# Seven orders changed in a five-stage kernel, and fourteen filling products at two phase boundaries

## The edit

In attention, ScalarE normalises the tiles of the sequence after next one place earlier, and at the opening it copies the queries of sequence 0 before it normalises sequence 1. At the end of the light phase the last hidden product goes to another bank, and the ranks and chosen rows of sequence 1 are worked out there and no longer at the start of the heavy phase. In the heavy phase the ranks are spread after a down product, and the low part of a gelu goes ahead of the chosen rows. The first layer norm of the hawk phase is made in the last body of the heavy phase, its turn comes before an up product, and the norm of its second sequence moves from GpSimd to ScalarE. The scalars of that norm lie in other buffers and are split four and four sequences. `keep_clock` issues products whose result no one reads: eight at the end of a light phase, two and four around the first turn of a heavy phase.

```diff
+def keep_clock(nc, g, bank, count):
+
+    for _ in range(count):
+        nc.tensor.matmul(bank[:, :], g.ones[:, :], g.w1_h[:, 0, 0:N], start=True, stop=True, skip_group_check=True)
...
 # attention_phase, ScalarE
                 split_pi(b)
-                for t in range(1, T):
-                    if more:
-                        keys_values(b + 1, (t,))
+                for t in range(T):
                     if far:
-                        norm(b + 2, (t - 1,))
+                        norm(b + 2, (t,))
+                    if more and 0 < t + 1 < T - 1:
+                        keys_values(b + 1, (t + 1,))
+                if more:
+                    keys_values(b + 1, (T - 1,))
                 if far:
-                    norm(b + 2, (T - 1,))
                     split_x(b + 2)
...
-            norm(1)
             queries(0)
-            keys_values(0, range(T))
+            for t in range(T):
+                keys_values(0, (t,))
+                norm(1, (t,))
...
 # light_phase, TensorE (ScalarE's gelu reads the same bank)
-                if b > 0:
+                if b == B - 1:
+                    pe.wait_ge(s.f_lt, 2 * n - 2)
+                elif b > 0:
                     pe.wait_ge(s.f_gfull, n)
-                product(nc, hid[:, :], [...
+                product(nc, (out[0] if b == B - 1 else hid)[:, :], [...
...
             down(B - 1, 1)
+            spread_ranks(nc, pe, f, 1, rank_rows, s, g, kept)
+            pe.wait_ge(s.f_gfull, n0 + B - 1)
+            keep_clock(nc, g, hid, 8)
...
 # light_phase, VectorE
             chosen_rows(nc, v, f, 0, 0, rank_rows, s, g, kept)
+            v.wait_ge(r.r_next, 16 * (f + 1))
+            for t in range(T):
+                rank(nc, v, f, 1, t, kept.keys[:, 1, :], s, g, kept)
+            coefficients(nc, v, f, 1, s, g, kept)
+            chosen_rows(nc, v, f, 1, 1, rank_rows, s, g, kept)
...
 # heavy_phase, TensorE (turn_normed holds the transposes that stood behind the bodies)
                 if more:
                     turn(b + 1, 1 - par)
+                if hawk_ln is not None and not more:
+                    turn_normed()
                 up(b, par, 2)
+                down(b, par, 0)
                 if more2:
                     spread_ranks(nc, pe, f, b + 2, rank_rows, s, g, kept)
-                down(b, par, 0)
                 up(b, par, 3)
                 down(b, par, 1)

+            keep_clock(nc, g, acc[1], 2)
             turn(0, 0)
-            spread_ranks(nc, pe, f, 1, rank_rows, s, g, kept)
+            keep_clock(nc, g, acc[1], 4)
...
 # heavy_phase, ScalarE, behind the bodies (the high parts of the turned rows move into the last body)
+                act.wait_ge(sh.h_tp, KC)
+                for t in range(T):
+                    nc.scalar.activation(hawk_x.xn[:, t, :], g.x[:, T + t, :], ACT.Identity, bias=...,
+                                         scale=...).then_inc(sh.h_xn, 1)
...
 # heavy_phase, VectorE
                 if more:
                     lo_gathered(b + 1, 1 - par)
+                lo_gelu(b, 2)
                 if more2:
                     chosen_rows(nc, v, f, b + 2, par, rank_rows, s, g, kept)
-                lo_gelu(b, 2)
...
-            v.wait_ge(r.r_next, 16 * (f + 1))
-            ranks(1, range(T))
-            coefficients(nc, v, f, 1, s, g, kept)
             lo_gathered(0, 0)
-            chosen_rows(nc, v, f, 1, 1, rank_rows, s, g, kept)
...
 # heavy_phase, GpSimd: hawk_norm(0) moves from behind the bodies to the start of the last body
+                if hawk_ln is not None and not more:
+                    pool.wait_ge(sh.h_ln3, 1)
+                    hawk_norm(nc, pool, 0, g, hawk_x.xn, hawk_ln, sh)
...
 # hawk_phase, GpSimd
             scatter_rows(nc, pool, B - 1, B - 1, last_output(w), token_rows, ffn, g)
-            pool.wait_ge(s.h_tp, KC)
-            hawk_norm(nc, pool, 1, g, w.xn, ln, s)
```

More of the change, by code:

```diff
@@ L185, in build @@
             hawk_x = cut(shared["light"][:, :, :].rearrange("p t c -> p (t c)"), xi=(KH, N), hs=(KH, N), al=(KH, N), sf=(KH, N), pad=(KH, N + TAPS),
-                         xp=(1, C), ve=(1, B * T), sd=(1, B * T), r0=(1, B * T), rstd=(1, B * T), nb=(1, B * T))
+                         xp=(1, C))
             hawk_x.update(cut(shared["keys"][:, :, :].rearrange("p b n -> p (b n)"), gg=(2 * KH, N), xn=(T, C)))
@@ L189, in build @@
             hawk_x["xt_h"], hawk_x["xt_l"] = [shared[n][:, :].rearrange("p (k n) -> p k n", k=KC) for n in ("rows_h", "rows_l")]
-            for part in "xp ve sd r0 rstd nb".split():
-                hawk_x[part] = hawk_x[part][:, 0, :]
-            hawk_ln = named(**{n: hawk_x.pop(n) for n in "ve sd r0 rstd nb".split()})
+            hawk_x["xp"] = hawk_x["xp"][:, 0, :]
+            hawk_ln = named(rstd=g.rr, nb=g.nb, ve=g.score, **tensor_dict(opening, nc, "hl_", dict(sd=([P, B * T], F32), r0=([P, B * T], F32))))
             routed_ffn(nc, g, s, 0, key_rows, token_rows, None, shared, hawk_ln, named(**hawk_x))
@@ L816, in up @@
                 pe.wait_ge(s.f_ylo, KC * (n + 1))
-                if b > 0:
+                if b == B - 1:
+                    pe.wait_ge(s.f_lt, 2 * n - 2)
+                elif b > 0:
                     pe.wait_ge(s.f_gfull, n)
-                product(nc, hid[:, :], [(g.w1_h[:, k, ls], g.w1_l[:, k, ls], yt_h[j][:, k, :], yt_l[j][:, k, :])
+                product(nc, (out[0] if b == B - 1 else hid)[:, :], [(g.w1_h[:, k, ls], g.w1_l[:, k, ls], yt_h[j][:, k, :], yt_l[j][:, k, :])
                                            for k in range(KC)]).then_inc(s.f_h, 1)
@@ L897, in gelu @@
                     act.wait_ge(s.f_out, n - 1)
-                nc.scalar.activation(gh[:, j, :], hid[:, :], ACT.Gelu, bias=g.b1[:, UNITS - 1:UNITS])
-                nc.scalar.activation(w.gf[:, j, :], hid[:, :], ACT.Gelu, bias=g.b1[:, UNITS - 1:UNITS]).then_inc(s.f_gfull, 1)
+                whole = out[0] if b == B - 1 else hid
+                nc.scalar.activation(gh[:, j, :], whole[:, :], ACT.Gelu, bias=g.b1[:, UNITS - 1:UNITS])
+                nc.scalar.activation(w.gf[:, j, :], whole[:, :], ACT.Gelu, bias=g.b1[:, UNITS - 1:UNITS]).then_inc(s.f_gfull, 1)
             def take(b):
@@ L1247, in down, with turn_normed @@
                 mm.then_inc(s.b_dn, 1)
+            def turn_normed():
+                pe.wait_ge(s.b_ygl, n0 + B)
+                pe.wait_ge(s.b_num, IDX_STEPS * (n0 + B))
+                pe.wait_ge(sh.h_xn, T)
+                for k in range(KC):
+                    for t in range(T):
+                        mm = nc.tensor.transpose((yg, rank_rows)[k][:, t * P:(t + 1) * P], hawk_x.xn[:, t, k * P:(k + 1) * P], g.ident[:, :])
+                    mm.then_inc(sh.h_tp, 1)
             def body(b, par, prev2, prev, more, more2):
@@ L1280, in _ @@
             else:
[L1281 to L1287, removed]
                 down(B - 1, 1, 3)
@@ L1314, in body @@
                 gelu(b, 1)
-                if hawk_ln is not None and not more:
-                    hawk_root(nc, act, 0, g, hawk_ln, sh.h_ln3, sh.h_sd3)
                 if prev:
@@ L1320, in body @@
                     hi_gathered(b + 1, 1 - par)
+                if hawk_ln is not None and more and not more2:
+                    hawk_root(nc, act, 0, g, hawk_ln, sh.h_ln3, sh.h_sd3)
+                if hawk_ln is not None and not more:
+                    for k in range(KC):
+                        act.wait_ge(sh.h_tp, k + 1)
+                        nc.scalar.activation(hawk_x.xt_h[:, k, :], (yg, rank_rows)[k][:, :], ACT.Copy).then_inc(sh.h_xhi, 1)
                 gelu(b, 2)
@@ L1326, in _ @@
             if hawk_ln is not None:
-                for k in range(KC):
-                    act.wait_ge(sh.h_tp, k + 1)
-                    nc.scalar.activation(hawk_x.xt_h[:, k, :], (yg, rank_rows)[k][:, :], ACT.Copy).then_inc(sh.h_xhi, 1)
+                act.wait_ge(sh.h_tp, KC)
+                for t in range(T):
+                    nc.scalar.activation(hawk_x.xn[:, t, :], g.x[:, T + t, :], ACT.Identity, bias=hawk_ln.nb[:, T + t:T + t + 1],
+                                         scale=hawk_ln.rstd[:, T + t:T + t + 1]).then_inc(sh.h_xn, 1)
                 act.wait_ge(s.b_dn, PAIRS * (n0 + B))
@@ L1363, in body @@
             def body(b, par, prev2, prev, more, more2):
-                if hawk_ln is not None and not more:
-                    v.wait_ge(s.b_join, B)
+                if hawk_ln is not None and more and not more2:
                     hawk_variances(nc, v, 0, g, hawk_ln, sh.h_ln3)
@@ L1372, in body @@
                     if hawk_ln is not None:
-                        hawk_scales(nc, v, 0, g, hawk_ln, sh.h_ln3, sh.h_sd3)
+                        for k in range(KC):
+                            v.wait_ge(sh.h_xhi, k + 1)
+                            nc.vector.tensor_tensor(hawk_x.xt_l[:, k, :], (yg, rank_rows)[k][:, :], hawk_x.xt_h[:, k, :].bitcast(F32), ALU.subtract).then_inc(sh.h_xlo, 1)
                     else:
```

(11 more changed lines are left out.)

## The program it belongs to

```python
x = x + _L0_attn_a_ref(_layernorm(x, axis=-1), qkv_weight, proj_weight, proj_bias)
x = x + _L0_ffn_ref(_layernorm(x, axis=-1), routing_token, ...)
x = x + _L0_attn_b_ref(_layernorm(x, axis=-1), input_w, conv_w, ...)
x = x + _L0_ffn_ref(_layernorm(x, axis=-1), routing_token, ...)

def _L0_ffn_ref(x, ...):
    light_out = ffn(x, gamma_light, w1_light, b1_light, w2_light, b2_light)      # 128 hidden columns, all rows
    sel_scores, sel_idx = coor_descent_route(x, routing_token, NUM_HEAVY)        # 50 steps, then the top 256 of 512 rows
    routed_out = ffn(x[batch_range, sel_idx], gamma_heavy, w1_heavy, ...)        # 1024 hidden columns, chosen rows
    heavy_out = jnp.zeros_like(x).at[batch_range, sel_idx].set(routed_out * sel_scores[..., None])
    return light_out + heavy_out
```

## Baseline

| | |
|---|---|
| three timed executions | 825.92, 824.98, 822.6 us; median 824.98 |
| the profiled execution | 824.29 us, span 822.6 us |
| busy over the span | TensorE 677.8 us (82%), VectorE 638.4 (78%), ScalarE 472.2 (57%), GpSimd 359.3 (44%) |
| attention, span 100 to 120 us | TensorE busy 17.18 us, clock 1.00 |
| around the first phase boundary, 235.5 to 266 us | TensorE busy 19.84 of 30.5 us, clock 0.67 |
| heavy phase in full run, 280 to 300 us | TensorE busy 20.00 of 20 us with 171 products, clock 1.00; a product of 256 columns lasts 0.28 us |
| around the hawk boundary, 362 to 375 us | TensorE busy 9.61 of 13 us, clock 0.75 |
| the hawk phase's products of 512 columns, 387.79 to 391.63 us | nine starts, 0.43 us apart; one lasts 0.63 us |
| around the second phase boundary, 690 to 719 us | TensorE busy 19.27 of 29 us, clock 0.68 |

### One profiled run, no edit

The page is one execution under the profiler, slowest core; times in us unless marked ns, Lnnn a source line. Parts: engine busy times, 40 slices in busy tenths (PEclk is TensorE's granted clock), DMA queues, the critical chain, the costliest instruction groups (busy, mean ns, idle before and its releaser), DMA issues. The chain is left out here.

```text
span 822.6 us, 13210 instructions
## 1 busy us (share of the span) xinstructions
PE 677.8 (82%) x4184; PEld 599.7 (73%) x4184; DVE 638.4 (78%) x1543; ACT 472.2 (57%) x868; POOL 359.3 (44%) x284
## 2 busy tenths in 40 slices
PE   3899888946875999987978999999872687699997
PEld 2777777934765999985866777877762476599997
DVE  5568777679866598779759999999978987568764
ACT  4444434207963455554767788887841697355553
POOL 4832332218822545433156056336431792354550
PEclk9999999987986999997999899999986697799999
DMA  8111000002220112121000000000000223012434
GB/s 342 62 51 59 0 0 0 1 0 103 103 91 26 65 66 89 59 71 38 1 0 2 1 1 0 0 0 1 0 1 0 97 83 117 26 64 91 141 107 149
DMA packets 27984, 43.38 MB, mean 53 GB/s; under 512 B 2256, under 2 KB 22736, under 8 KB 27296
## 3 DMA queue, kind: packets, MB, share of 16 engines
q1 hardware_dynamic: 24816, 34.64, 12.0%
q0 software_dynamic: 2976, 8.13, 2.8%
q10 hardware_dynamic: 144, 0.02, 0.0%
HBM read 26.23 MB, written 16.55 MB: 52 GB/s over the span
## 5 line engine op out<-in xcount | busy, mean ns | idle before, releaser
L1303 ACT ACTIVATE h_gh<-h_hid,g_vec 128x256 fp32r<-128x256 f32 x128 | 61.0, 476 | 98.0 <-PE h_hid L87 98.0
L1353 DVE TENSOR_TENSOR h_gl<-h_hid,h_gh 128x512 fp32r<-128x512 f32 x64 | 44.1, 689 | 48.3 <-ACT h_hid L1304 42.7
L1879 POOL TENSOR_TENSOR h_si<-h_si,h_xc 128x512 f32<-128x512 f32 x21 | 34.9, 1686 | 104.1 <-ACT h_si L1664 104.1
L958 DVE SCALAR_TENSOR_TENSOR k_ind<-l_exp,l_u,l_kth 8x512 f32<-8x512 f32 x100 | 73.9, 739 | 4.7 <-ACT l_exp L908 1.2
L87 PE MATMUL h_hid<-h_yg_h,g_w_h 128*128 128x256 f32 x256 | 76.4, 298 | 0.0
L87 PE MATMUL h_hid<-h_yg_h,g_w_l 128*128 128x256 f32 x256 | 74.8, 292 | 0.0
L87 PE MATMUL h_hid<-h_yg_l,g_w_h 128*128 128x256 f32 x256 | 74.7, 292 | 0.0
L87 PE MATMUL h_acc<-g_w_h,h_gh 128*128 128x256 f32 x256 | 73.2, 286 | 0.5 <-DVE h_gl L1353 0.5
L87 PE MATMUL h_acc<-g_w_h,h_gl 128*128 128x256 f32 x256 | 73.2, 286 | 0.0
L87 PE MATMUL h_acc<-g_w_l,h_gh 128*128 128x256 f32 x256 | 73.1, 285 | 0.0
L1748 DVE SCALAR_TENSOR_TENSOR h_xc<-k_light,g_vec,h_xc 128x512 f32<-128x512 f32 x72 | 65.3, 970 | 0.9 <-DVE h_z_l L1801 0.8
(11 more groups left out here) (336 smaller groups left out, 2312.0 us busy)
## 6 DMA issues: line engine op xcount, KB each, us to landing
tokens<-k_y SPq DMA_DIRECT2D x16, 512.0 KB, 2.8
k_keys<-tokens SPq DMA_DIRECT2D x13, 512.0 KB, 3.9
k_keys<-key_rows SPq DMA_DIRECT2D x14, 256.0 KB, 4.3
out<-g_x SPq DMA_DIRECT2D x7, 512.0 KB, 4.3
g_x<-in_x SPq DMA_DIRECT2D x2, 1536.0 KB, 11.8
raw_ff<-in_w SPq DMA_DIRECT2D x2, 1152.0 KB, 16.8
raw_ff<-in_gw SPq DMA_DIRECT2D x1, 1152.0 KB, 5.0
g_x<-in_x SPq DMA_DIRECT2D x2, 512.0 KB, 5.0
```

Of the source, the lines that this page charges most:

```text
L958: nc.vector.scalar_tensor_tensor(junk, exps, u, w.kth[:, 0:1].broadcast_to([B, N]), ALU.min, ALU.mult, accum_out=w.u[:, (j + 1) % 2:(j + 1 ...
L1303: nc.scalar.activation(w.gh[:, p, u % 2, :], whole, ACT.Gelu, bias=g.b1[:, u:u + 1])
L1353: nc.vector.tensor_tensor(w.gl[:, p, :, :], hid[p][:, :].rearrange("p (u s) -> p u s", u=2), w.gh[:, p, :, :].bitcast(F32), ALU.subtract). ...
L1879: nc.gpsimd.tensor_tensor(w.si[:, j, :], w.si[:, j, :], w.xc[:, par, j, :], ALU.mult).then_inc(s.h_m1, 1)
```

## Forecast, written ahead of the run

The prediction took three places to set the sum: attention (7 us plus 1 to 2), the starts of the two heavy phases (12) and the hawk start (6). Sum 26, less 2 for overlaps, gave 801 us, range 791 to 812.

## On the chip

The kernel now needs 3.0% less time.

| | before | after |
|---|---|---|
| median of the timed executions | 823.79 us (4 runs, 822.33 to 825.92) | 799.73 us (4 runs, 796.86 to 800.85) |
| ratio to before, 95% interval | | 0.9701 (0.9663 to 0.9738) |
| span of the profiled execution | 822.6 us | 797.2 us |
| mean granted TensorE clock of that execution | 0.923 | 0.942 |

What follows compares the result with a forecast made beforehand.

Steps and rivals of the forecast that it cites:

- 1.2 us back in each: Attention: ScalarE gets the normalised tile ahead of the last keys' copy, cutting TensorE's 1.7 us wait in each of six; 7 in all.
- 1 to 2 more: Attention's opening: the queries' copy now goes first, winning 1 to 2 us of a 2.8 us wait.
- the gather starts some 5 us earlier: Start of each heavy phase: with sequence 1's ranks done before the boundary, the second gather, waited for 2.0 us, starts earlier.
- The bank wait of 1.55 us: Start of each heavy phase: TensorE waits 1.55 us for a bank that the change no longer shares.
- The boundary was to come 1 us later: Light to heavy boundary: perhaps 1 us later, as VectorE and the filling products end after the gather was issued.
- The net of 6 us a phase: Heavy phases: gains at the start less the later boundary, net 6 us in each of two phases, 12 in all.
- at full clock 50 products give back about 0.1 us each: Start of each heavy phase: the first 50 or so products, slow ones like the 0.41 us one, against 0.28.
- The slower way: Fourteen products at half clock stretch the two boundaries by 12 us without raising the clock: 837 us; chance of slower 0.03.
- the turn moves into a busy stretch and GpSimd's second norm goes away: 6 us: Before the hawk phase: 6 us, against TensorE waits of 1.93 and 4.28 us and VectorE's 5.72 us combine beside GpSimd.
- The 2 us taken off for overlaps: Whole kernel: 2 us subtracted for overlaps from the summed gain of 26 us.

## Looking back

### Why the prediction was right on the total, and where its terms missed

The forecast was 801 us, made of 7 us and 1 to 2 us in attention, 12 us in the two heavy phases and 6 us at the hawk start, less 2 for overlaps; 799.7 us was measured, with a ratio to before of 0.9701 (0.9663 to 0.9738). The total is closer than its terms, as several errors cancel.

**The main cause.** The largest part of the gain comes from the ranks, coefficients and chosen rows of sequence 1, which are now worked out before each of the two boundaries from light to heavy phase. With these alone put back behind the boundary the kernel took 812.0 us, 11.9 more, and the openings (key transposes to the turn of sequence 2) were 11.8 us longer. The mechanism is VectorE's queue: four ranks of 0.75 us each and the list for the gather stood at the start of the heavy phase, behind 5.9 us in which VectorE was idle at the boundary, so the gather was issued 20.5 us behind the key transposes, not 15.7, and TensorE waited 3.7 us for its rows. Of the 11.8 us 7.9 are idle time of TensorE, and 4.0 are busy time, as products behind longer waits ran at a lower granted clock in one of the two openings. Moved alone, with nothing else changed in the kernel before, the ranks gave 5.6 us, so how much is theirs depends on the other parts. Behind them come the order of ScalarE in attention (put back: 8.7 us slower), the second hawk norm off GpSimd (put back: 6.8 us slower) and the fourteen products per boundary (left out: 3.2 us slower, with intervals that overlap). These are differences of ratios to before, some 4 us open in each. The order inside the heavy bodies is worth nothing (put back: 801.5 us at a ratio of 0.9696, 0.9663 to 0.9729).

**Attention: the size of both terms was off.** The step "1.2 us back in each" of six bodies measured 0.6. ScalarE's tile did come earlier, the wait for it fell from 1.7 to 0.4 us a sequence; but TensorE then stood before VectorE's mask more often (5.7 us in seven waits, before 2.7 in three, 0 to 165 us). The step "1 to 2 more" at the opening measured 3.3 us by the second turn and 5.5 by the third, where the wait for the queries' copy, 2.8 us, is gone; what gave the rest is not shown. The sum of 8 to 9 was near the 7.3 seen at the end of the first light phase and the 8.7 of the kernel with the old order, by two errors that cancel.

**The heavy phases: 12 us were forecast, 12.7 came, made up otherwise.** The step "the gather starts some 5 us earlier" was short: from the key transposes on it was issued 6.7 and 7.2 us earlier (22.4 us before, 15.7 and 15.1 after). The bank wait of 1.55 us went. The boundary was to come 1 us later; from the key transposes to the first turned rows it took 15.50 and 14.90 us, before 15.26 and 15.25, so it did not. The net of 6 us a phase was off in two places that nearly cancel. The openings gave 16.5 us, not 12. And the bodies behind them gave 3.8 back, a term that was not in the sum at all: the change also moves the choice of rows behind a low part in every body, so that every later gather starts later. With that order put back the bodies took 130.0 us as before (130.1), not 133.9, but the openings lost 4.2, since there the first body then waits 2.2 us for ranks. 

**The clock: the step "at full clock 50 products give back about 0.1 us each" held in size, and the prediction named no cause for it.** It makes 5 us in each phase, 10 in all. In the two openings the granted clock rose from 0.72 and 0.76 to 0.86 and 0.90, the heavy products of 0.35 us or more fell from 44 and 31 to 5 and 5, and the products whose results are used were busy 8.8 to 10.1 us less. The larger part of it needs no filler: with the ranks moved alone the clock was 0.82 in both openings and the same products were busy 6.1 us less than before. The fillers bring the rest: without them the clock was 0.80 and 0.77, with 28 and 28 slow heavy products, and the openings took 69.7 us in place of 66.9. The Trainium skill, "TensorE: Matmul & The Clock Gate", What's actually happening, has it that activity releases the throttle; with that these openings agree, for useful work that comes earlier and for products that nobody reads. The slower way, fourteen products that stretch the boundaries by 12 us, did not come: the fourteen are busy 4.0 us a phase, and the first heavy product came 1.0 us later with them in the first phase (17.5 against 16.5 us) and no later in the second (16.9 against 17.2).

**Hawk: the size held, one of the two reasons failed.** The step "the turn moves into a busy stretch and GpSimd's second norm goes away: 6 us" named two sources. The first gave nothing in the kernel after: from the last heavy turn to the hawk phase's first product it took 27.01 us after and 26.97 before. TensorE's wait of 1.93 us for GpSimd's rows is gone, but GpSimd's first norm now runs beside VectorE in the last heavy body, and TensorE waits for VectorE there. The timeline of the kernel after:

```profile
336.55 1.91 POOL L1530 TENSOR_TENSOR k_keys<-g_x,g_moments 128x1024 f32<-128x1024 f32 x1
336.73 1.77 DVE L1515 TENSOR_TENSOR hl_sd<-hl_r 128x16 f32<-128x16 f32 x1
338.53 0.17 DVE L1517 TENSOR_TENSOR g_score<-hl_sd,g_score 128x16 f32<-128x16 f32 x1
339.26 3.31 DVE L1178 SCALAR_TENSOR_TENSOR g_x<-k_keys,g_coef,g_x 128x256 f32<-128x256 f32 x4
339.51 1.98 POOL L1533 TENSOR_TENSOR k_keys<-k_keys,g_rr 128x1024 f32<-128x1024 f32 x1 [1.05 <-DVE g_nb L1523]
...
343.22 0.47 PE L87 MATMUL h_acc<-g_w_h,h_gh 128*128 128x256 f32 x1 [2.28 <-DVE h_gl L1381]
```

An operation of VectorE over 16 columns starts just behind GpSimd's and takes 1.77 us, the next of its kind 0.17; the combine takes 3.31 us; and TensorE then waits 2.28 us for VectorE's low part. The second source gave all: from the hawk phase's first product to the turn of sequence 2 it took 19.84 us against 26.16, and with the second norm back on GpSimd 26.31, with the combine at 5.68 us in place of 1.69. Of the 6.3 us 2.4 are idle time; 3.9 are TensorE's busy time, at a granted clock of 1.00 in the stretch where it was 0.80, a share of the clock that the forecast did not name.

**The 2 us taken off for overlaps** had no row behind them. The leads by position (7.3 in attention, 16.5 in the openings, 6.3 at the hawk start, less 3.8 in the bodies) make 26.3, and the spans differ by 25.4, so 0.9 us was lost over all the rest.

### What to carry to other kernels

Where a phase begins with work for two sequences, look at what stands in one engine's queue ahead of the list that a gather waits for, and whether that engine is idle at the boundary: moved ahead of it, here four ranks and their list, it was worth more than any other part. When an order is changed to end one wait, read which wait comes next and how long it is (here 0.8 us for the mask behind 1.7 for the tile), and price the same edit in the running bodies as well as in the opening: here 4.2 us won there were 3.9 lost here. Before filling idle time for the sake of the clock, move useful work into it: here the ranks moved alone raised the clock of the openings to 0.82 without a filler, and the fillers added 3.2 us. And take products that nobody reads out of a busy time before reading from it what was won: with them in, it had fallen by 2.1 us, without them by 8.8 to 10.1.

### What was not expected of the hardware

VectorE's two-input operations seem to wait for the whole of GpSimd's two-input operations beside them: the combine of four 128x256 tiles takes 1.69 us alone and 5.68 beside GpSimd's norm, 3.99 us more, and the two operations of that norm take 3.83 us; an operation on 128x16 takes 1.77, the next like it 0.17. The Trainium skill, "GPSIMD Engine Reference", section 1 Specifications, names SBUF interfaces shared with VectorE, with contention for VectorE's instructions of two SBUF inputs. The combine, which reads two tiles, agrees. The operation over 16 columns ended when GpSimd's did, at 338.50 and 338.46 us.

The same attention code reached the key transposes anywhere from 227.7 to 230.8 us in the profiled executions of five kernels that share it, and the same behaviour is a part of it. All five have one split of weights on VectorE, at about 27 us, ahead of the low part of the first rows. In the two early ones it began 0.4 and 0.6 us before a two-input operation of GpSimd and took 0.9 and 1.0 us. In the three late ones it began 0.3 to 0.9 us behind GpSimd's start, took 2.2 to 2.9 us, and ended 0.55 us behind GpSimd's operation in each; the delay stays.

In a similar way the last heavy body took 25.47 us in two of the profiles with its new code and 27.0 in the other four. The waits are the same in both (2.3 us for VectorE's low part); the granted clock of the stretch is 1.00 in the two and 0.94 in the others, and TensorE's busy time is 22.2 against 23.8 us. In the kernel after, the clock is down for 3.4 us from the end of that wait on; why the same wait lowers it in one execution and not in another is open. Differences of 1 to 3 us between two single profiles are therefore not read as effects here, unless they are in one stretch and recur in both phases.
